# A ternary feed-forward whose convolution and second quantising read PSUM

### What does this kernel compute?

```python
def layernorm(x, w, b):
    mu = jnp.mean(x, axis=-1, keepdims=True)
    var = jnp.var(x, axis=-1, keepdims=True)
    return (x - mu) * jax.lax.rsqrt(var + EPS) * w + b
lat = layernorm(latents, ln_l_w, ln_l_b)
ctx = layernorm(context, ln_c_w, ln_c_b)
q = (lat @ Wq)...                       # 16 heads of 64
k, v = jnp.split(ctx @ Wkv, 2, axis=-1)
attn = softmax(clip(q @ k.T * scale, -11.0, 11.0))
x = x + (attn @ v) @ Wo + bo

def act_quant(x):                       # one scale for each token
    scale = 127.0 / jnp.clip(jnp.max(jnp.abs(x), axis=-1, keepdims=True), 1e-05)
    return jnp.clip(jnp.round(x * scale), -128, 127) / scale
def weight_quant(w):                    # one scale, values -1, 0, 1
    scale = 1.0 / jnp.clip(jnp.mean(jnp.abs(w)), 1e-05)
    return jnp.clip(jnp.round(w * scale), -1, 1) / scale
h = bit_linear(x, w1)                   # 256 -> 1024, both quantised
h = depthwise_conv1d(h, conv_w, conv_b) # three taps over the tokens
h = jax.nn.silu(h)
x = x + bit_linear(h, w2)               # 1024 -> 256, both quantised
```

### What does the change do?

Before, a hidden tile is scaled from its bank into a padded SBUF buffer; ScalarE makes the centre tap with the bias and the first tap, GpSimd adds the two, VectorE adds the last tap. After, the tile is scaled in place in its bank, ScalarE makes the centre tap, and VectorE adds the first and the last tap, reading the bank at an offset of one column. The second quantising reads the turned scales in PSUM, and VectorE makes both of its halves. The latent rows are turned into a buffer of their own behind the value projections, and ScalarE copies them. The order behind the loop is another, the output projection is split in halves, and in the last feed-forward the tiles go through the four score banks in a ring, with the down projection of the batch before among them.

```diff
-        h_pad = sb("h_pad", [P, 2, SEQ + 2])
+        latT = sb("latT", [P, DK, SEQ])
         side = sb("side", [P, 2, SEQ])
         act_h = sb("act_h", [P, HID_TILES, SEQ])
         top = sb("top", [P, 2, SEQ])
+        scaled = key_sum[:, 0, :, :]
         z = flat(side[:, :, :]).rearrange("p (q d) -> p q d", d=DIM)
-        up = top[:, 1, :]
...
-        EARLY_JOBS = [("ctx", 0, "a"), ("ctx", 1, "a")] + [("k", f, "a") for f in range(PAIRS)] + [("v", f, "a") for f in range(8)]
-        JOBS = EARLY_JOBS + [("lat", 0, "d"), ("lat", 1, "d")] + [("q", f, "d") for f in range(PAIRS)]
+        EARLY_JOBS = [("ctx", 0, "a"), ("ctx", 1, "a")] + [("k", f, "a") for f in range(PAIRS)] + [("v", f, "a") for f in range(8)] + [("lat", 0, "a"), ("lat", 1, "a")]
+        JOBS = EARLY_JOBS + [("q", f, "d") for f in range(PAIRS)]
...
-            return b * USES + (WEIGHT_USES - USES + i)
+            return b * USES + (WEIGHT_USES - USES + i) - (TOP if b is BATCH else 0)
+
+        def ring(n):
+
+            return score_ps[:, n % 4, :]
+
+        def tile(b, n):
+
+            return (n + HID_TILES // 2) % HID_TILES if b is BATCH else n
+
+        def wide_bank(b, f):
+
+            return ring(H + f) if b is BATCH else bank[:, :]
...
-        XQ_AFTER = {JOB_AT["q", 4]: 0, JOB_AT["q", 6]: 1}
+        XQ_AFTER = {JOB_AT["q", 5]: 0, JOB_AT["q", 6]: 1}
         TOP_AFTER, UP_AFTER = JOB_AT["k", 7], JOB_AT["v", 4]
+        DOWN_AFTER = (0, 2)
...
-
-                def add_side(b, f):
-
-                    pool.wait_ge(S["centre"], b * HID_TILES + (f + 1 - HID_TILES))
-                    pool.tensor_tensor(act_h[:, f, :], act_h[:, f, :], side[:, f % 2, :], ALU.add).then_inc(S["side_added"], 1)
-
-                def scale_even(b):
-
-                    for n in range(HID_TILES // 2):
-                        if n == 0:
-                            pool.wait_ge(S["bank_read"], use(b, UP) + 1)
-                        else:
-                            pool.wait_ge(S["hq_ready"], b * HID_TILES + (2 * n - 1 - HID_TILES))
-                        pool.tensor_tensor(side[:, 0, :], up, act_h[:, 2 * n, :], ALU.mult).then_inc(S["scaled_even"], 1)
...
-                        if not first:
-                            add_side(b, p)
-                    if not first:
-                        scale_even(b)
 
                 over_batches(pool, own.over_turns(BATCH - 2, PAIRS * 2, body))
-                for f in range(HID_TILES):
-                    add_side(BATCH, f)
-                scale_even(BATCH)
...
-                            mm = pe.matmul(to, wq[:, k, f * P:(f + 1) * P], rowsT[:, k, :], start=k == 0, stop=k == DK - 1)
+                            mm = pe.matmul(to, wq[:, k, f * P:(f + 1) * P], latT[:, k, :], start=k == 0, stop=k == DK - 1)
...
-                def project_out(b):
+                def project_out(b, half):
                     pe.wait_ge(S["normed"], (b + 1) * PAIRS)
-                    for q in range(TOK_TILES):
+                    for q in range(2 * half, 2 * half + 2):
                         for k in range(PAIRS):
-                            mm = pe.matmul(value_ps[:, q // 2, (q % 2) * DIM:(q % 2 + 1) * DIM], oT[:, k, q * P:(q + 1) * P], wo[:, k, :],
+                            mm = pe.matmul(value_ps[:, half, (q % 2) * DIM:(q % 2 + 1) * DIM], oT[:, k, q * P:(q + 1) * P], wo[:, k, :],
                                            start=k == 0, stop=k == PAIRS - 1)
-                        if q % 2:
-                            mm.then_inc(S["wo_mm"], 1)
+                    mm.then_inc(S["wo_mm"], 1)
...
+                def free_ring(n):
+
+                    if n < 4:
+                        pe.wait_ge(S["clipped"], BATCH * STEPS)
+                    else:
+                        pe.wait_ge(S["tail_read"], n - 3)
...
-                    pe.wait_ge(S["bank_read"], use(b, H + f))
+                    if b is BATCH:
+                        pe.wait_ge(S["tail_read"], XQ + DK)
+                        free_ring(H + f)
+                    else:
+                        pe.wait_ge(S["bank_read"], use(b, H + f))
                     for k in range(DK):
-                        mm = pe.matmul(bank[:, :], w1T[:, k, f * P:(f + 1) * P], xqT[:, k, :], start=k == 0, stop=k == DK - 1)
-                    mm.then_inc(S["bank_written"], 1)
+                        mm = pe.matmul(wide_bank(b, f), w1T[:, k, tile(b, f) * P:(tile(b, f) + 1) * P], xqT[:, k, :], start=k == 0, stop=k == DK - 1)
+                    mm.then_inc(S["tail_written" if b is BATCH else "bank_written"], 1)
...
+                            if p < PAIRS and k == 2 and not first:
                                 wide(b, p)
...
-                        project_out(b)
+                        project_out(b, 0)
+                        project_out(b, 1)
                     else:
+                        project_out(b, 0)
                         turn_top(b)
+                        project_out(b, 1)
                         turn_spread(b, "up_spread", UP)
-                        project_out(b)
-                    if not first:
+                    if not (first or last):
                         down(b, 0)
                         down(b, 1)
...
                 for f in range(HID_TILES):
                     wide(BATCH, f)
+                    if f in DOWN_AFTER:
+                        down(BATCH - 1, DOWN_AFTER.index(f))
...
+                    elif kind == "lat":
+                        s = act.activation(latT[:, f, :], from_bank, ACT.Identity, scale=ln_col[:, 0, f:f + 1], bias=ln_col[:, 1, f:f + 1])
...
+                    if b is BATCH:
+                        act.wait_ge(S["tail_written"], UNDO + 1)
+                        act.copy(undo[:, :], ring(UNDO)).then_inc(S["tail_read"], 1)
+                    else:
+                        act.wait_ge(S["bank_written"], use(b, UNDO) + 1)
+                        act.copy(undo[:, :], bank[:, :]).then_inc(S["bank_read"], 1)
+
+                def centre(b, f):
+
+                    act.wait_ge(S["wide_scaled"], b * HID_TILES + (f + 1 - HID_TILES))
+                    if b is BATCH and f == HID_TILES // 2:
+                        act.wait_ge(S["bank_written"], use(BATCH - 1, Y + 1) + 1)
+                    t = tile(b, f)
+                    act.activation(act_h[:, t, :], wide_bank(b, f), ACT.Identity, scale=taps[:, 1, t:t + 1], bias=taps[:, 3, t:t + 1]
+                                   ).then_inc(S["centre"], 1)
...
-                        if not first and j == UP_AFTER:
-                            copy_up(b)
                     if last:
                         silu(b, HID_TILES - 1)
-                        copy_up(b)
...
-                    outer_taps(BATCH, f)
-                for f in range(HID_TILES):
-                    silu(BATCH, f)
-                copy_up(BATCH)
+                    centre(BATCH, f)
+                    if f:
+                        silu(BATCH, f - 1)
+                silu(BATCH, HID_TILES - 1)
...
                 def tokens_stats(b):
-                    dve.wait_ge(S["wo_added"], b * 2)
...
 
                 def scale_wide(b, f):
 
-                    dve.wait_ge(S["bank_written"], use(b, H + f) + 1)
-                    if f >= 2:
-                        dve.wait_ge(S["centre"], b * HID_TILES + (f - 1 - HID_TILES))
-                        dve.wait_ge(S["conv_done"], b * HID_TILES + (f - 1 - HID_TILES))
-                    dve.tensor_tensor(h_pad[:, f % 2, 1:SEQ + 1], bank[:, :], undo[:, :], ALU.mult).then_inc(S["bank_read"], 1)
+                    if b is BATCH:
+                        dve.wait_ge(S["tail_written"], H + f + 1)
+                        if f == 0:
+                            dve.wait_ge(S["tail_read"], UNDO + 1)
+                    else:
+                        dve.wait_ge(S["bank_written"], use(b, H + f) + 1)
+                    to = wide_bank(b, f)
+                    dve.tensor_tensor(to, to, undo[:, :], ALU.mult).then_inc(S["wide_scaled"], 1)
+
+                def first_tap(b, f):
+                    dve.wait_ge(S["centre"], b * HID_TILES + (f + 1 - HID_TILES))
+                    t = tile(b, f)
+                    own.done(dve.scalar_tensor_tensor(out=act_h[:, t, 1:SEQ], in0=wide_bank(b, f)[:, 0:SEQ - 1], scalar=taps[:, 0, t:t + 1],
+                                                      in1=act_h[:, t, 1:SEQ], op0=ALU.mult, op1=ALU.add))
 
                 def last_tap(b, f):
-                    dve.wait_ge(S["side_added"], b * HID_TILES + (f + 1 - HID_TILES))
-                    dve.scalar_tensor_tensor(out=act_h[:, f, :], in0=h_pad[:, f % 2, 2:SEQ + 2], scalar=taps[:, 2, f:f + 1], in1=act_h[:, f, :],
-                                             op0=ALU.mult, op1=ALU.add).then_inc(S["conv_done"], 1)
+                    own.wait()
+                    t = tile(b, f)
+                    dve.scalar_tensor_tensor(out=act_h[:, t, 0:SEQ - 1], in0=wide_bank(b, f)[:, 1:SEQ], scalar=taps[:, 2, t:t + 1],
```

(175 more changed lines are left out.)

26 lines of the change are left out of this document (13 added, 13 removed).

### Where does the old version spend its time?

How to read it: one execution, slowest core, us unless ns; L and a number is a source line. 1 busy time by engine, 2 the same in 40 slices (tenths; PEclk the granted TensorE clock), 3 DMA queues, 4 the chain that set the end, 5 groups by cost and what they waited for, 6 DMA issues and landing times. The chain is left out here.

```text
span 1680.1 us, 21296 instructions
## 1 busy us (share of the span) xinstructions
PE 1316.1 (78%) x6125; PEld 718.1 (43%) x6126; DVE 1208.9 (72%) x2633; ACT 885.8 (53%) x1876; POOL 432.2 (26%) x279
## 2 busy tenths in 40 slices
PE   3778877888778877529999588998889988999452
PEld 1344444434434433428999432363235323532221
DVE  3999999999999999443333346736875787568755
ACT  3888888888888888111112134533552455146221
POOL 3201200220031000030000406703842473258322
PEclk8989889988999899658999789999989999999665
DMA  6666634663366231483111330110011001001100
GB/s 200 186 199 193 187 120 138 169 175 108 116 177 195 100 122 55 159 292 113 37 37 34 126 113 1 26 26 13 1 41 29 6 21 29 13 1 26 26 12 13
DMA packets 102788, 152.83 MB, mean 91 GB/s; under 512 B 8736, under 2 KB 64240, under 8 KB 101296
## 3 DMA queue, kind: packets, MB, share of 16 engines
q1 hardware_dynamic: 97264, 144.01, 28.6%
q0 software_dynamic: 1984, 4.72, 1.0%
q10 hardware_dynamic: 3456, 3.15, 0.6%
HBM read 115.80 MB, written 10.88 MB: 75 GB/s over the span
## 5 line engine op out<-in xcount | busy, mean ns | idle before, releaser
L454 ACT ACTIVATE a_prob<-a_prob,a_neg_max 128x512 f32<-128x512 f32 x512 | 366.7, 718 | 58.3 <-DVE a_neg_max L558 50.9
L558 DVE CUSTOM_DVE_ANT_0 a_prob<-a_bank,a_mask 128x512 f32<-128x512 f32 x512 | 335.6, 674 | 5.0 <-PE a_bank L350 5.0
L350 PE MATMUL a_bank<-a_k_packed,a_q_packed 96*128 96x512 bf16 x512 | 192.5, 411 | 127.3 <-DVE a_neg_max L558 112.5
L1563 ACT ACTIVATE c_prob<-c_prob 128x1024 f32<-128x1024 f32 x128 | 133.9, 1054 | 140.1 <-DVE c_prob L1670 139.1
L576 DVE SCALAR_TENSOR_TENSOR a_attn<-a_prob,a_coef 128x512 f32<-128x512 f32 x256 | 202.1, 790 | 7.0 <-PE a_bank L359 3.9
L1670 DVE TENSOR_SCALAR c_prob<-c_scores 128x1024 f32<-128x1024 f32 x128 | 153.0, 1209 | 53.3 <-PE c_scores L1329 52.8
L359 PE MATMUL a_bank<-ident,a_attn 128*128 128x128 f32 x1024 | 171.9, 294 | 7.8 <-ACT a_attnT L462 7.8
L359 PEld LDWEIGHTS a_bank<-ident,a_attn 128*128 128x128 f32 x1024 | 130.8, 151 | 98.3 <-ACT a_attnT L462 45.5
L1271 POOL TENSOR_TENSOR c_key_sum<-c_key_sum,c_prob 128x1024 f32<-128x1024 f32 x64 | 156.0, 2438 | 21.9 <-ACT c_prob L1563 16.4
L1329 PE MATMUL c_scores<-c_qT,c_kT 64*128 64x512 f32 x512 | 137.0, 641 | 28.7 <-DVE c_prob L1670 26.5
L280 POOL TENSOR_TENSOR a_part<-a_rest,a_v 128x512 bf16<-128x512 f32 x32 | 45.5, 1423 | 438.0 <-DVE a_rest L521 438.0
(11 more groups left out here) (247 smaller groups left out, 2005.4 us busy)
## 6 DMA issues: line engine op xcount, KB each, us to landing
a_mask<-in_mask_Bx16xSxS_ff_dram SPq DMA_DIRECT2D x64, 1024.0 KB, 5.4
b_w_all<-in_L_ffn_W_dram SPq DMA_DIRECT2D x16, 1024.0 KB, 13.5
a_k_packed<-a_part SPq DMA_DIRECT2D x96, 128.0 KB, 4.3
a_q_packed<-a_part SPq DMA_DIRECT2D x96, 128.0 KB, 5.4
c_recip_b<-c_recip_d SPq DMA_DIRECT2D x16, 512.0 KB, 5.9
x_sorted<-zeros SPq DMA_DIRECT2D x26, 128.0 KB, 5.5
b_x_slots<-x_sorted SPq DMA_DIRECT2D x26, 128.0 KB, 2.0
b_y_sorted<-b_y_slots ACTq DMA_DIRECT2D x24, 128.0 KB, 1.7
```

The lines of the kernel that those rows point to most:

```text
L350: pe.matmul(score_ps[n % 4][:, :], q_packed[:, hm, q * P:(q + 1) * P], k_packed[:, hm, :], start=True, stop=True).then_inc(S["scores"], 1)
L454: act.activation(tile, tile, ACT.Exp, bias=neg_max[:, h % 2, q, m:m + 1], scale=-1.0, accum_out=row_sum[:, h % 2, m, q:q + 1]).then_inc(S[ ...
L558: dve.tensor_tensor_reduce(prob[:, h % 2, q, m, :], score_ps[(u * MAPS + m) % 4][:, :], mask[:, h % 2, q, :], -1.0, 3.0e38, ALU.add, ALU.m ...
L1563: act.activation(tile, tile, ACT.Exp).then_inc(S["exp"], 1)
```

### How fast was the old version?

| | |
|---|---|
| median of 3 executions | 1681.34 us (1677.77 to 1681.73) |
| the profiled execution, its own time | 1682.11 us |
| its span | 1680.1 us |
| TensorE matmuls busy | 1316.1 us, 78% |
| VectorE busy | 1208.9 us, 72% |
| ScalarE busy | 885.8 us, 53% |
| GpSimd busy | 432.2 us, 26% |
| one clip of the scores, 128x1024 | 1209 ns, 128 of them |

### What was expected?

TensorE was taken as the floor of the pair loops, with chains through VectorE and GpSimd setting the rest. Savings of 19 (loops) + 8 (latent rows) + 10 (end) = 37 us gave 1644 us, range 1628 to 1662.

### What happened to the run time?

The kernel now needs 3.0% less time.

The changed kernel takes 1629.49 us (median of 4, 1627.39 to 1632.42) against 1681.53 us before, measured with it: 51.9 us or 3.1% less, a ratio of 0.9695 with a 95% interval of 0.9673 to 0.9717.

What follows compares the result with a forecast made beforehand.

Steps and rivals of the forecast that it cites:

- The loops with feed-forward lose 19 us, 7 each in the middle and 5 in the last: Three pair loops with feed-forward: the two middle ones lose 7 us each, the last 5, together 19 us.
- What is extra in the loops is waiting for GpSimd, 23 us in all: Feed-forward loops: their extra time is waiting; the last tap averages 1549 ns and waits 23 us in all for GpSimd.
- its other half: Convolution in the loops: VectorE taps read from PSUM cost like a multiplication that reads PSUM, 690 ns.
- Turning the latent rows early gives 8 us: Ahead of the queries: turning latent rows with the keys removes TensorE's 10.8 us in four waits, of which 8 count.
- The end gives 10 us: Behind the last loop: output projection and token statistics move up, second quantising's delay is mostly hidden; net 10 us gained.
- the 10 predicted: Behind the last loop: the token statistics, which waited for the down projection until 1608.5 us, move up by some 10 us.
- The strongest way to slower, one bank held from matmul to last tap: Chained work stretches 24 pairs by 1.5 us, second quantising outweighs gains behind the loops: 1715 us; chance of slower 0.04.

### Why was the prediction right, and where its sum was off?

The prediction was 1644 us, 37 us less; measured were 1629.5 us, 52 us less, inside its range of 1628 to 1662, though only 1.5 us above its lower end.

The main cause is that VectorE's convolution taps no longer read two operands from SBUF while GpSimd runs. In the three loops with feed-forward a tap of two SBUF operands took 1861 ns in the mean before, and 751 ns behind the last clip; with one operand in PSUM it takes 742. VectorE works in order, so a stretched tap delays the clip behind it and TensorE waits for the clip. With the scaled tile put back into SBUF and the order of all work kept, the two taps took 1754 and 1035 ns, TensorE's wait for clips in the three loops went from 11.6 back to 24.3 us (22.1 before the change), and the kernel took 1646.8 us: 17.3 us of the 52 hang on the place of one operand. Putting back the whole old convolution cost no more, 17.7 us. The load of GpSimd is not the cause: with its additions back, but done after VectorE's tap, which read PSUM, the kernel took 1630.9 us.

- *The loops with feed-forward lose 19 us, 7 each in the middle and 5 in the last.* As a forecast of the loops this term was 12 us too small: they lost 30.9, from 83.7, 83.2 and 78.4 us to 71.5, 74.5 and 68.4. With the old convolution back in the loops they are 19.5 us longer, so the term has the size of the convolution alone. The prediction gave no working for the 7 and the 5, so that it agrees this closely is in part luck.
- *What is extra in the loops is waiting for GpSimd, 23 us in all.* This reading was wrong twice. Only 12.7 us of that wait lie in the loops, and 10.2 behind the last clip. And the wait is not needed to explain the cost: with VectorE never waiting for GpSimd but its tap reading SBUF, the tap took 1648 ns and the kernel 1645.2 us, nearly the 1647.2 of the whole old convolution. What carried the sum was its other half, to cost the new taps like a multiplication that reads PSUM, 690 ns; they took 742. A wait for GpSimd costs as well where it is made long, 13.7 us with 37 us of it ahead of a tap that reads PSUM, but there TensorE waited for the bank that the tap held (6.3 us) and not longer for clips.
- *Moving the first four normalising multiplications out of each loop.* The sum has no term for this part of the change. They too have two SBUF operands, stood between the clips of the last pair, and took up to 2.8 us each. Put back alone they cost 6.5 us in the medians, with single executions from 1630.0 to 1642.3 us; in the profiled one, which is 6.4 us longer from the first clip on, some 2.7 us of that go with a lower granted clock in the first loop (0.95 against 1.00). Before the change they also met the stretched taps. The rows of VectorE in the last pair of the second loop, before, show both between the third clip and the fourth:

```profile
1235.54 2.44 DVE L1756 SCALAR_TENSOR_TENSOR c_act_h<-c_h_pad,c_taps,c_act_h 128x512 f32<-128x512 f32 x1
1237.89 2.83 DVE L1688 TENSOR_TENSOR c_qT<-c_qT,c_recip_b 128x512 f32<-128x512 f32 x1
1240.65 1.21 DVE L1670 TENSOR_SCALAR c_prob<-c_scores 128x1024 f32<-128x1024 f32 x1
```

The fourth clip came so late that TensorE had no work left and waited for the exponential behind it, 8.0 us in all at the ends of the three loops. The group of those matmuls, before and then after:

```profile
L1340 PE MATMUL c_values<-c_prob,c_v 128*64 128x512 f32 x512 | 126.9, 617 | 8.0 <-ACT c_prob L1563 8.0
```

```profile
L1330 PE MATMUL c_values<-c_prob,c_v 128*64 128x512 f32 x512 | 124.4, 610 | 0.0
```

This wait is 0.0 in the changed kernel, and also where only the taps or only the multiplications were put back, so it took both. About 7 us of the loops' 30.9 come back in neither run (30.9, less the 19.5 of the old convolution and the 4.3 by which the three loops grew with the multiplications back). This wait, which begins ahead of the end of the last clip, goes with them; that it is all of them is not shown.

- *Turning the latent rows early gives 8 us.* TensorE's wait ahead of the queries went from 10.8 to 1.0 us; 8.6 us of it stood in the three gaps between the loops. The gaps are 9.5 us shorter, and TensorE's idle time in them fell by 9.4, from 20.4 to 11.0. Nothing else was undone there by itself, so this stays an agreement of size.
- *The end gives 10 us.* It gave 6.0, 119.7 to 113.7 us. The token statistics start 39.5 us after the last clip rather than 48.1, 8.6 us earlier as against the 10 predicted. The last convolution gave the difference back, as the rows of the end below show: its second tile stands behind half of the down projection of the batch before, which waits for the second quantising, and VectorE waited 3.81 us for it. No run put the second quantising back alone. Its multiplications went from 1401 ns with two SBUF operands to 686 ns with one in PSUM, but VectorE now makes 32 of them rather than 16, so its time there fell only from 22.4 to 20.6 us.
- *The strongest way to slower, one bank held from matmul to last tap.* It did not come about: VectorE waits 5.6 us in all ahead of the first taps of three loops, and TensorE's weight loads for the next tile wait 8.3 us in all for the last taps, over 24 tiles.

The timeline of the end, after: quantising ends, tile 0 is scaled, TensorE runs the down projection (L1424), and only then tile 1 (L1407).

```profile
1567.30 0.76 DVE L1818 TENSOR_SCALAR c_act_h<-c_key_sum 128x512 bf16<-128x512 f32 x2
1568.10 0.70 DVE L1770 TENSOR_TENSOR c_scores<-c_scores,c_undo 128x512 f32<-128x512 f32 x1
1568.12 2.10 PE L1424 MATMUL d_bank<-c_w2T,c_act_h 128*128 128x256 bf16 x9 [5.03 <-DVE c_act_h L1818]
...
1569.59 2.13 PE L1424 MATMUL d_bank<-c_w2T,c_act_h 128*128 128x256 bf16 x9
1571.51 1.73 PE L1407 MATMUL c_scores<-c_xqT,c_w1T 128*128 128x512 bf16 x4
1572.61 0.70 DVE L1770 TENSOR_TENSOR c_scores<-c_scores,c_undo 128x512 f32<-128x512 f32 x1 [3.81 <-PE c_scores L1407]
```

### What carries over to other kernels?

Before a mean is used, split it by stage: 1549 ns was 1861 in the loops and 751 behind them, and that difference pointed to the cause. Before an elementwise instruction is put on VectorE beside a busy GpSimd, count its SBUF operands: where the same row shows 0.73 us in one place and 2.1 us in another, look for a GpSimd instruction that lies over it. If one operand comes from a matmul anyway, read it in PSUM rather than copy it out first. When a diff reorders work beside its main idea, cost every instruction that leaves the loop, not only those that the idea is about.

### What was not expected of the hardware?

GpSimd's load mattered little by itself: 33.3 us of additions in three loops, with nothing on VectorE waiting for them, left the kernel at 1630.9 us against 1629.5. Scaling a tile in place in PSUM took 698 ns against 690 into SBUF, and a tap that reads PSUM from an offset of one column 742 ns. A very small copy was drawn out too, though it has only one input: one that copies 128x8 numbers took 2.20 us in the third loop, after, where the shortest of its eight executions took 165 ns. GpSimd's addition beside it runs from 1315.46 to 1317.82 us, and the copy ends 0.04 us behind it; that the overlap is the cause is not shown by a run.

```profile
1315.66 2.20 DVE L1635 COPY c_now<-moments 128x8 f32 x1
1317.77 0.16 DVE L1636 COPY c_now<-rstd 128x4 f32 x1
```
